# Filter in the frequency domain over 16 images: slots of 16 rows of one channel block, moved by even and odd channels

**Profiler page.** The page is one execution under the profiler, slowest core; times in us unless marked ns, Lnnn a source line. Parts: engine busy times, 40 slices in busy tenths (PEclk is TensorE's granted clock), DMA queues, the critical chain, the costliest instruction groups (busy, mean ns, idle before and its releaser), DMA issues.

```text
span 1370.3 us, 34035 instructions
## 1 busy us (share of the span) xinstructions
PE 1162.0 (85%) x14810; PEld 767.5 (56%) x14810; DVE 924.1 (67%) x1525; ACT 313.3 (23%) x865; POOL 0.2 (0%) x4
## 2 busy tenths in 40 slices
PE   7998888988898888888978888888898988888864
PEld 3565655655565554655646556565665656556553
DVE  0476785767758676685667857577576766857677
ACT  2322213122131221313212132221312213222210
POOL 0000000000000000000000000000000000000000
PEclk9999999999999999999999999999999999999998
DMA  9969999999999999999999999999999999999949
GB/s 356 406 253 416 403 412 414 393 410 391 417 413 398 414 391 416 413 400 412 391 410 403 413 411 394 409 402 415 409 397 399 400 416 412 406 413 396 415 180 374
DMA packets 148706, 541.12 MB, mean 395 GB/s; under 512 B 16848, under 2 KB 17232, under 8 KB 148432
## 3 DMA queue, kind: packets, MB, share of 16 engines
q1 hardware_dynamic: 148560, 538.96, 98.9%
HBM read 270.45 MB, written 268.44 MB: 393 GB/s over the span
## 4 chain that ended last, share of the span: by engine, by line
PE 42%; DMA 34%; DVE 15%; SPq 4%; issue 3%; ACT 1%; DVEq 0%
DMA out<-x_slots 21%; PE ps L493 16%; DMA x_slots<-in_x 13%; DVE x_slots L749 10%; PE ps L432 8%; PE ps L474 6%; PE ps L611 4%; PE ps L456 3%; SPq L358 3%; PE ps L450 3%; DVE spectrum L865 2%; PE ps L543 1%; SPq L364 1%; PE ps L570 1%; ACT image L680 1%
## 5 line engine op out<-in xcount | busy, mean ns | idle before, releaser
L749 DVE TENSOR_TENSOR x_slots<-ps,x_slots 128x1024 f32<-128x1024 f32 x512 | 604.0, 1219 | 157.8 <-PE ps L493 157.8
L493 PE MATMUL ps<-room,w_out_sb 32*128 32x256 f32 x4096 | 295.3, 401 | 105.8 <-DVE x_slots L749 104.5
L432 PE MATMUL ps<-x_slots,w_in_sb 128*32 128x256 f32 x4096 | 291.5, 389 | 40.5 <-DMA x_slots<-in_x 37.2
L493 PEld LDWEIGHTS ps<-room,w_out_sb 32*128 32x128 f32 x4096 | 194.2, 185 | 193.3 <-issue 187.9
L640 ACT COPY projected<-ps 128x256 f32<-128x256 f32 x256 | 95.4, 373 | 446.1 <-PE ps L432 446.1
L432 PEld LDWEIGHTS ps<-x_slots,w_in_sb 128*32 128x32 f32 x4096 | 99.2, 109 | 157.5 <-DMA x_slots<-in_x 66.6
L474 PE MATMUL ps<-mats_sb,spectrum 128*128 128x128 f32 x1024 | 146.3, 286 | 4.6 <-DVE spectrum L865 4.6
L742 DVE TENSOR_TENSOR image<-image,ps 128x128 f32<-128x128 f32 x128 | 50.7, 396 | 143.4 <-PE ps L450 143.4
L474 PEld LDWEIGHTS ps<-mats_sb,spectrum 128*128 128x128 f32 x1024 | 126.5, 194 | 32.3 <-issue 23.2
L456 PE MATMUL ps<-mats_sb 128*128 128x256 bf16 x938 | 138.2, 275 | 4.3 <-DMA mats_sb<-in_mats 4.3
L450 PE MATMUL ps<-mats_sb,projected 128*128 128x128 f32 x512 | 112.6, 301 | 18.6 <-ACT projected L640 17.4
(11 more groups left out here) (54 smaller groups left out, 544.7 us busy)
## 6 DMA issues: line engine op xcount, KB each, us to landing
x_slots<-in_x SPq DMA_DIRECT2D x512, 512.0 KB, 10.4
out<-x_slots SPq DMA_DIRECT2D x512, 512.0 KB, 9.9
bin_counts_sb<-in_bin_counts SPq DMA_DIRECT2D x1, 1150.5 KB, 17.1
mats_sb<-in_mats SPq DMA_DIRECT2D x1, 546.0 KB, 3.5
w_out_sb<-in_w_out_t SPq DMA_DIRECT2D x8, 16.0 KB, 10.7
theta_sb<-in_theta SPq DMA_DIRECT2D x1, 65.0 KB, 9.6
reach_sb<-in_reach SPq DMA_DIRECT2D x1, 65.0 KB, 10.2
w_in_sb<-in_w_in_t SPq DMA_DIRECT2D x1, 16.0 KB, 3.2
```

The source lines that it names most:

```text
L432: mm = nc.tensor.matmul(pj[BAND * j:BAND * j + BAND, :], w_in_sb[:, k, :], xs[:, b.slot(t), k, 2 * W * rows:2 * W * rows + 2 * W], start=( ...
L493: mm = nc.tensor.matmul(expanded[n % 3][:, bank, columns], w_out_sb[rows, e, P * k:P * k + P], y_sb[block % 4][rows, :], start=True, stop= ...
L749: nc.vector.tensor_tensor(rows, expanded[n % 3], rows, ALU.add).then_inc(added, 1)
```

**Starting point.**

| | us |
|---|---|
| time before, median of 3 runs | 1373.99 (1373.87 to 1375.19) |
| the profiled execution, its own time | 1372.08 |
| its span in the profile | 1370.3 |
| PE busy | 1162.0 (85%) |
| DVE busy | 924.1 (67%) |
| ACT busy | 313.3 (23%) |
| q1, the queue of SyncE | 98.9% of 16 DMA engines' span, 538.96 MB |
| HBM over the span | 270.45 MB read, 268.44 MB written, 393 GB/s |

**Reference program.**

```python
x_proj = jnp.einsum('mc,bchw->bmhw', w_in, x)              # 256 channels -> 16 modes
fs = fftshift(fft2(x_proj, norm='ortho'))
mag = jnp.abs(fs)
# the mean magnitude over the modes, beyond a radius, is summed into 180 bins of angle,
# smoothed; the two strongest peaks (or the maximum) give two angles
gain = ...                                                  # 1.2 near them, 0.8 elsewhere beyond the radius, 1.0 inside it
x_enh = ifft2(ifftshift(fs * gain), norm='ortho').real
out = jnp.einsum('cm,bmhw->bchw', w_out, x_enh)             # 16 modes -> 256 channels
return x + out
```

**Modification.** A slot now holds a unit: 16 rows (two tiles) of one channel block, again 1 MB. Unit 2n + k is the block k of the tiles 2n and 2n + 1. It is moved as two transfers, one of the even and one of the odd channels: 64 rows of 8 KB each. The units 0, 1, 14 and 15 are loaded by rows (the tile t, then t + 1; 128 rows of 4 KB), and the units 0 and 1 are stored so as well. Both transfers of a unit wait for the adds of both of its tiles where it is stored by channels, and a slot is free when both stores have landed. The number of slots stays 23. One tile less is projected ahead of the stream (`AHEAD` 2, with 8 warming products in its place), and the pairs of the old batch are spread over the steps one step tighter at the end.

```diff
--- before.py
+++ after.py
@@ -32,10 +32,10 @@
 BANDS = P // BAND
 PARTS = 3
 
-AHEAD = 3
+AHEAD = 2
 WARM_BEFORE = {8: 16}
 
-EXPANDS = [(s,) for s in range(9)] + [(9, 10), (11, 12), (13, 14), (15,), (), (), (), ()]
+EXPANDS = [(s,) for s in range(8)] + [(8, 9), (10, 11), (12, 13), (14, 15), (), (), (), (), ()]
 PAIRS = 2 * TILES
 BLOCKS = 8
 BLOCK_TILES = TILES // BLOCKS
@@ -55,12 +55,20 @@
 
 ORDER = [(t + i, k) for t in range(0, TILES, 2) for k in range(NK) for i in range(2)]
 ADDED = {pair: n + 1 for n, pair in enumerate(ORDER)}
+UNITS = TILES
 FIRST_STORES = 4
-STORES_PER_TILE = 3
-NEEDED = max(ADDED[t, k] for t in range(TILES - SPARE) for k in range(NK))
-LATE_HALVES = [(t, k) for t in range(SPARE, TILES) for k in range(NK)]
-SPARE_HALVES = [(t, k) for t in range(SPARE) for k in range(NK)]
-STORES_BETWEEN = 3
+NEEDED = 2 * (UNITS - SPARE)
+BY_ROWS = (0, 1, UNITS - 2, UNITS - 1)
+LATE_PARTS = [(unit, part) for unit in range(SPARE, UNITS - 2) for part in range(2)]
+LATE_PARTS += [(UNITS - 2, 0), (UNITS - 1, 0), (UNITS - 2, 1), (UNITS - 1, 1)]
+SPARE_PARTS = [(0, 0), (1, 0), (0, 1), (1, 1)] + [(unit, part) for unit in range(2, SPARE) for part in range(2)]
+TRANSFERS_BETWEEN = 3
+
+
+def unit_of(t, k):
+
+    return NK * (t // 2) + k
+
 
 BANK_MODES = 3
 HALF_BANKS = -(-M // BANK_MODES)
@@ -193,8 +201,8 @@
     onehot_len = sum((end - first) * (hi - lo) for first, end, lo, hi in tiers)
 
 
-    x_tiles = x.rearrange("b (k p) (t r) w -> b t p k (r w)", k=NK, r=ROWS)
-    out_tiles = out.rearrange("b (k p) (t r) w -> b t p k (r w)", k=NK, r=ROWS)
+    x_units = x.rearrange("b (k p) (u r) w -> b u k p (r w)", k=NK, r=2 * ROWS)
+    out_units = out.rearrange("b (k p) (u r) w -> b u k p (r w)", k=NK, r=2 * ROWS)
 
     with ExitStack() as ctx:
         def sb(name, shape, dt=F32):
@@ -203,7 +211,8 @@
         def sem(name):
             return ctx.enter_context(nc.semaphore(name))
 
-        xs = sb("x_slots", [P, SLOTS, NK, ROWS * W])
+        xs = sb("x_slots", [P, SLOTS, 2 * ROWS * W])
+        part_of = lambda t: slice(ROWS * W * (t % 2), ROWS * W * (t % 2) + ROWS * W)
         mats_sb = sb("mats_sb", [P, mats.shape[1]])
         w_in_sb = sb("w_in_sb", [P, NK, BAND])
         w_out_sb = sb("w_out_sb", [P, 2, C])
@@ -282,8 +291,10 @@
         w_in_loaded = sem("w_in_loaded")
         tables_in = sem("tables_in")
         cleared = sem("cleared")
-        x_loaded = [[sem(f"x_loaded{s}_{k}") for k in range(NK)] for s in range(SLOTS)]
-        slot_free = [[sem(f"slot_free{s}_{k}") for k in range(NK)] for s in range(SLOTS)]
+        x_loaded = [sem(f"x_loaded{s}") for s in range(SLOTS)]
+        row_loaded = [{(t, k): sem(f"row_loaded{t}_{k}_{odd}") for t in (0, 1, TILES - 2, TILES - 1)
+                       for k in range(NK)} for odd in range(2)]
+        slot_free = [sem(f"slot_free{s}") for s in range(SLOTS)]
         projected = sem("projected_ready")
         pc_copied = sem("projected_copied")
         transposed = sem("transposed")
@@ -322,15 +333,16 @@
             def at(self, per_batch, n):
                 return per_batch * self.number + n
 
-            def slot(self, t):
-                return (TILES * self.number + t) % SLOTS
-
-            def loads(self, t):
-                return (TILES * self.number + t) // SLOTS + 1
-
-            def freed(self, t):
-                uses = (TILES * self.number + t) // SLOTS
-                return 16 * uses
+            def slot(self, unit):
+                return (UNITS * self.number + unit) % SLOTS
+
+            def loads(self, unit):
+
+                use = UNITS * self.number + unit
+                return sum(u % UNITS not in BY_ROWS for u in range(use % SLOTS, use + 1, SLOTS))
+
+            def freed(self, unit):
+                return 32 * ((UNITS * self.number + unit) // SLOTS)
 
             def before(self):
                 return Batch(self.number - 1)
@@ -351,64 +363,78 @@
             sp.wait_ge(cleared, 1)
             sp.dma_start(w_in_sb[:, :, 0:M], w_in_t.rearrange("(k p) m -> p k m", k=NK)).then_inc(w_in_loaded, 16)
 
-            def load(b, t, k):
-                slot = b.slot(t)
-                if b.freed(t) > 0:
-                    sp.wait_ge(slot_free[slot][k], b.freed(t))
-                sp.dma_start(xs[:, slot, k], x_tiles[b.number, t][:, k]).then_inc(x_loaded[slot][k], 16)
-
-            def store(b, n):
-                t, k = ORDER[n]
-                slot = b.slot(t)
-                sp.wait_ge(added, b.at(PAIRS, n + 1))
-                sp.dma_start(out_tiles[b.number, t][:, k], xs[:, slot, k]).then_inc(slot_free[slot][k], 16)
+            def load(b, unit, part):
+                slot = b.slot(unit)
+                if b.freed(unit) > 0:
+                    sp.wait_ge(slot_free[slot], b.freed(unit))
+                whole = x_units[b.number, unit // NK, unit % NK]
+                if unit in BY_ROWS:
+                    t = NK * (unit // NK) + part
+                    sp.dma_start(xs[:, slot, part_of(t)], whole[:, part_of(t)]).then_inc(row_loaded[b.number % 2][t, unit % NK], 16)
+                else:
+                    sp.dma_start(xs[part:P:2, slot], whole[part:P:2]).then_inc(x_loaded[slot], 16)
+
+            def store(b, unit, part):
+                slot = b.slot(unit)
+                t, k = NK * (unit // NK), unit % NK
+                whole = out_units[b.number, unit // NK, k]
+                if unit < 2:
+                    sp.wait_ge(added, b.at(PAIRS, ADDED[t + part, k]))
+                    sp.dma_start(whole[:, part_of(t + part)], xs[:, slot, part_of(t + part)]).then_inc(slot_free[slot], 16)
+                else:
+                    sp.wait_ge(added, b.at(PAIRS, ADDED[t + 1, k]))
+                    sp.dma_start(whole[part:P:2], xs[part:P:2, slot]).then_inc(slot_free[slot], 16)
 
             def step(b):
 
 
 
                 if b.number == 0:
-                    for t in range(TILES):
-                        for k in range(NK):
-                            load(b, t, k)
-                        if t == BANDS:
+                    for unit in range(UNITS - 2):
+                        for part in range(2):
+                            load(b, unit, part)
+                        if unit == BANDS:
                             sp.wait_ge(cleared, 2)
                             for n in range(2 * BANDS):
                                 sp.dma_start(w_out_sb[M * n:M * n + M, n % 2, :], w_out_t).then_inc(tables_in, 16)
                             sp.dma_start(theta_sb[:], theta).then_inc(tables_in, 16)
                             sp.dma_start(reach_sb[:], reach).then_inc(tables_in, 16)
+                    for unit, part in LATE_PARTS[-4:]:
+                        load(b, unit, part)
                     sp.dma_start(counts_sb[:], bin_counts).then_inc(tables_in, 16)
-                    for t, k in SPARE_HALVES:
-                        load(b.after(), t, k)
+                    for unit, part in SPARE_PARTS:
+                        load(b.after(), unit, part)
                     return
 
                 issued = 0
-                for i, (t, k) in enumerate(LATE_HALVES):
-                    due = min(FIRST_STORES + STORES_PER_TILE * i // NK, NEEDED)
+                for i, (unit, part) in enumerate(LATE_PARTS):
+                    due = min(FIRST_STORES + 3 * i // 2, NEEDED)
                     for n in range(issued, due):
-                        store(b.before(), n)
+                        store(b.before(), n // 2, n % 2)
                     issued = due
-                    load(b, t, k)
-                spare = 0
-                for n in range(issued, PAIRS):
-                    store(b.before(), n)
+                    load(b, unit, part)
+                spare, position, places = 0, 0, {}
+                for n in range(issued, 2 * UNITS):
+                    store(b.before(), n // 2, n % 2)
+                    places[n // 2] = position
+                    position += 1
                     if b.number + 1 < B:
-                        t, k = SPARE_HALVES[spare]
-                        if n >= ADDED[TILES - SPARE + t, k] - 1 + STORES_BETWEEN:
-                            load(b.after(), t, k)
+                        unit, part = SPARE_PARTS[spare]
+                        behind = places.get(UNITS - SPARE + unit, position)
+                        if n > 2 * (UNITS - SPARE + unit) and position - behind > TRANSFERS_BETWEEN:
+                            load(b.after(), unit, part)
                             spare += 1
+                            position += 1
                 if b.number + 1 < B:
-                    for t, k in SPARE_HALVES[spare:]:
-                        load(b.after(), t, k)
+                    for unit, part in SPARE_PARTS[spare:]:
+                        load(b.after(), unit, part)
 
             batches(step)
-            for n in range(PAIRS):
-                store(Batch(B - 1), n)
+            for n in range(2 * UNITS):
```

(17 more changed lines are left out.)

**Predicted.** The prediction took the kernel to be bound by its transfers. From 1374 us it took 31 us for longer packets, added 7 us for coarser waits and 1 us at the end, and got 1351 us, range 1328 to 1385.

**After the run.** The kernel now needs 2.5% more time.

| | before | changed |
|---|---|---|
| time, median, us | 1374.59 (1373.87 to 1376.91) | 1407.51 (1404.42 to 1413.63) |
| ratio, 95% interval | | 1.0249 (1.0231 to 1.0266) |
| span of the profiled execution, us | 1370.3 | 1407.1 |
| PE busy, us | 1162.0 | 1189.8 |
| DVE busy, us | 924.1 | 925.6 |

A forecast was written before the change was run, and what follows sets the result against it.

The forecast's parts named there:

- That transfers bound the kernel: In the middle of the run, DMA share 1.02 to 1.03 at 401 to 415 GB/s; a faster engine would change little.
- That longer packets raise the rate: On 52 of 64 transfers of a batch, 3% more rate saves 2.0 us per batch, 31 us over 15 batches.
- the price of the coarser waits: Where the queue runs low, stores and slots waiting for whole units lose 0.5 us per batch, 7 us in all.
- 1 us at the end: Behind the last add of the last batch stand 1 MB instead of 0.5 MB to store, 1 us lost.
- the hole in the queue behind the first stores: Between 583 and 593 us the queue already runs low, 0.97 and 363 GB/s, with the adds setting the pace.
- both waits that would deepen it: Stores wait for both tiles of a unit, slots for both stores; 0.5 us per batch was taken off.
- The rival named in the prediction: Packet size does not move the rate; coarser units and AHEAD 2 starve the queue 1.2 us per batch: 1392 us; slower 0.24.

**Why the prediction was wrong.**

It said 1351 us and faster; the changed kernel took 1407.5 us, 2.5% slower than before.

- **That transfers bound the kernel** was right. The engines' own work hardly changed (the adds take 604 and 603 us), and the same bytes took a span 37 us longer, while the time of the queue's packets stayed at 1355 us. PE had 28 us more of busy time, 18 us of them in the added warming products, and a mean granted clock of 0.970 instead of 0.989. Neither is the cause: with the new schedule and its warming products alone the kernel of before took 1374.8 us, and a kernel with the schedule, rows of 4 KB and slots freed by halves had a granted clock of 0.969 and took 1373.9 us.
- **That longer packets raise the rate** was right in sign and half as large as put. The prediction took 3% from one window of 2 us. A kernel that only copies x moved 420 GB/s in rows of 4 KB and 426 GB/s in rows of 8 KB, 1.4%. On 52 of 64 transfers of a batch of 83.4 us that is an estimated 1.0 us, 15 us over 15 batches, not 31. The page "DMA: Bandwidth & Descriptors" of the Trainium skill, in its section "Measured (HBM→SBUF, 128 partitions, SWDGE, issued from GpSimd)", gives about 10.5 ns for each of the 64 packets of a transfer of 4 KB. Here 4 packets fewer on each of the 16 engines saved 524288 B / 420 GB/s - 524288 B / 426 GB/s = 18 ns per transfer, an estimated 4.4 ns each. These packets are long ones and are issued from SyncE, and the measurement decides.
- **The step that failed is the price of the coarser waits.** It was set at 0.5 us per batch, 7 us, and 1 us at the end. With an estimated 15 us gained by the packets and 33 us lost in all, it is about 48 us. The prediction saw the hole in the queue behind the first stores and named both waits that would deepen it, the stores' for two tiles and the slots' for two stores, but laid the hole to the pace of the adds and gave no working for its 0.5 us. In the trace its edge is set by SyncE: it issues in order, and the first load behind the stores stops everything behind it until its slot is free. Where that load needed one store of 512 KB, SyncE stood 1.6 us on average; where it needed both stores of a unit, 2.8 us, and 4.0 us in the batch looked at closely. There the queue moved 328 GB/s for 15 us instead of for 5 us, and PE waited 3.0 and 2.6 us for tiles 8 and 10. On average a batch took 85.4 us instead of 82.9 us: the bytes missing in the first 20 us behind the first store are worth 1.1 us, and those missing between 50 and 70 us 1.3 us. The prediction did not have this second hole; the first load of the next batch waits for two stores in it, but that this wait opens it is not shown by itself.
- **The main cause** is that slots come free as a whole unit of 1 MB. It is shown outright with rows of 4 KB, and for a part in the changed kernel itself. With all units moved by rows of 4 KB, one tile at a time, and whole-unit freeing, the kernel took 1420 us; with nothing changed but each half of a slot freed by its own store, it took 1373.9 us, the time of before, and SyncE's stop fell from 5.1 to 2.1 us per batch. In the changed kernel itself, freeing by transfer and moving units 7 and 8 by rows, so that the first load waits for one store only, took back 14.6 us of the 33 us, to 1392.9 us; freeing by transfer without the second of these gave 1406.1 us. Moving units 7 and 8 by rows also unties tiles 8 and 9 in one channel block, and the two effects were not separated; that all units by rows with whole-unit freeing gave 1414.1 us, no gain, speaks for the freeing.
- **What stays open** is the rest: the changed kernel with freeing by transfer and units 7 and 8 by rows, whose first load behind the stores waits for one store only, is still 18 us over before (33 us with the packets' estimated gain of 15 us counted). Its profiled execution is its fastest, 1386.2 us, and the span is 14.1 us over before: 4.2 us of them pass ahead of the first batch's first store (83.9 us against 79.7 us), 8 us lie in the next 14 batches (83.4 us each against 82.9 us), and 2 us behind them. The first 20 us of a batch carried nearly what they did before (7.57 MB against 7.65 MB), but between 50 and 60 us the queue moved 370 GB/s against 403 GB/s, and there the first load of the next batch still waited for two stores, as it goes by rows into a slot stored by channels. The rival is that transfers by channels tie two tiles together: each store needs two adds, each even tile its neighbour's rows. Which of the two carries the rest is not shown.
- **The rival named in the prediction**, coarser units and a tile less at the head of a batch that starve the queue, had the right direction. Its 1.2 us per batch were 2.5 us (85.4 against 82.9), and the tile taken from the head did no harm. Put into the kernel before alone, the new schedule took 1374.8 us, no change. Taken out of the changed kernel, it left 1470.5 us: it saves 63 us there. The likely reason, read from the trace and not tested by itself, is that a third tile ahead needs units 2 and 3 whole: PE waited 4.2 us for them at the head of a batch.

**What to carry to other kernels.**

When one engine issues loads and stores in order, the grain at which buffers are freed can matter more than the length of the rows: here 1.4% of rate, about 1 us per batch, was outweighed by 1 to 4 us more per batch in which everything behind one waiting load stood still. Before slots are merged, ask for each first load behind a run of stores, at every place in a batch, what it waits for, and let every transfer free just the part that it moved, in the same form in which the next load will fill it. And a schedule has to be judged together with the layout: the same edit was worth nothing in one and 63 us in the other.

**What the runs showed of the hardware.**

- The time of the queue's packets was 1355 us in sum both before (98.9% of 1370.3) and after (96.3% of 1407.1), although longer packets are faster in a full queue (426 against 420 GB/s). The share sums the time of packets in flight and is no rate: in the hole it stood at 0.89 to 0.94 at 328 GB/s after the change and at 0.98 at 328 GB/s before, and with a full queue at 1.02 at 424 GB/s. Bytes per second in short windows tell a thin queue; the share alone hides it.
- The form of the set of partitions made no difference: 64 even or odd channels ran at 425 to 427 GB/s, 64 neighbouring ones at 425 to 426 GB/s. The Trainium skill's page "DMA: Bandwidth & Descriptors", section "Rules for kernel authors", says that transfers to two disjoint halves of the partitions share the same 16 engines; the equal rates agree with it.
- PE's clock fell to the lower level, 1.2 GHz, during a wait for x: in the changed kernel with the old schedule (three tiles ahead) PE waited 4.16 us until 700.56 us, and the mean granted clock was 0.81 from 695 to 700 us and 0.51 from 700 to 705 us. The span's mean was 0.989 before and 0.970 after the change, and one expansion matmul took 412 ns on average instead of 401. The page "TensorE: Matmul & The Clock Gate" of the Trainium skill, section "HAM oscillation — how this bites in real kernels", describes such waits for a DMA as what lets the clock fall; the trace agrees.
